# Filler products on TensorE ahead of two feed-forward layers and of attention

**Trace summary.** How to read it: one execution, slowest core, us unless ns; L and a number is a source line. 1 busy time by engine, 2 the same in 40 slices (tenths; PEclk the granted TensorE clock), 3 DMA queues, 4 the chain that set the end, 5 groups by cost and what they waited for, 6 DMA issues and landing times.

```text
span 217.2 us, 3624 instructions
## 1 busy us (share of the span) xinstructions
PE 139.5 (64%) x1005; PEld 123.1 (57%) x1005; DVE 119.6 (55%) x613; ACT 73.5 (34%) x231; POOL 94.2 (43%) x115
## 2 busy tenths in 40 slices
PE   0001529999979880968999965000049999999910
PEld 0000329999979770336877843000039999999910
DVE  1798902443547430556797898888202655546520
ACT  2019014334335220154757560401015343443400
POOL 8040077777200005788721303877500345464750
PEclk9999999999999997696999996555556999999985
DMA  4999516949998641111139601032588898886000
GB/s 127 306 373 308 158 36 227 344 113 348 153 399 326 230 125 38 46 39 39 36 111 301 170 0 51 36 111 100 221 265 294 299 322 276 260 317 244 3 5 0
DMA packets 28132, 38.85 MB, mean 179 GB/s; under 512 B 3380, under 2 KB 21721, under 8 KB 28112
## 3 DMA queue, kind: packets, MB, share of 16 engines
q1 hardware_dynamic: 23248, 31.83, 43.5%
q0 software_dynamic: 2752, 5.74, 9.9%
q10 hardware_dynamic: 2112, 1.05, 1.7%
HBM read 12.06 MB, written 9.25 MB: 98 GB/s over the span
## 4 chain that ended last, share of the span: by engine, by line
PE 46%; DVE 21%; DMA 11%; POOL 9%; issue 6%; SPq 2%; ACT 1%; POOLq 1%
PE bank L569 18%; PE bank L580 15%; POOL yin L361 4%; DMA spare<-blocks 3%; PE bank L551 2%; DVE norm L715 2%; PE bank L626 2%; DMA rows<-in_L_attn_x 2%; POOL rs L347 2%; POOL sorted L372 2%; DMA sorted<-rows,pos 2%; DVE stats L709 2%; PE bank L540 1%; DMA stage<-blocks 1%; PE bank L643 1%
## 5 line engine op out<-in xcount | busy, mean ns | idle before, releaser
L381 POOL DMA_INDIRECT out<-ybuf,xin x23 | 22.6, 984 | 32.2 <-DVE ybuf L1060 27.7
L441 ACT ACTIVATE xt<-bank 128x128 f32<-128x128 f32 x46 | 13.2, 286 | 55.3 <-PE bank L551 55.2
L354 POOL DMA_INDIRECT xin<-y,source x23 | 22.3, 968 | 20.4 <-DVE source L978 13.7
L361 POOL DMA_INDIRECT yin<-sorted,pos x16 | 16.3, 1021 | 31.2 <-DMA sorted<-ybuf 27.3
L551 PE MATMUL bank<-ident,xin 128*128 128x128 f32 x46 | 13.8, 303 | 16.4 <-DMA xin<-sorted 12.0
L1044 DVE TENSOR_SCALAR hid<-bank,blocks 128x128 f32<-128x128 f32 x32 | 9.0, 344 | 24.4 <-PE bank L569 24.4
L418 ACT ACTIVATE rows<-rows,shift,rstd 128x128 f32<-128x128 f32 x32 | 12.7, 481 | 26.7 <-DVE shift L750 26.7
L372 POOL DMA_INDIRECT sorted<-rows,pos x16 | 15.7, 980 | 13.5 <-DVE pos L851 9.1
L569 PE MATMUL bank<-xt,blocks 128*128 128x128 f32 x128 | 21.3, 321 | 0.0
L347 POOL TENSOR_TENSOR rs<-var,minus_half 128x2 f32<-128x2 f32 (+3 forms) x12 | 12.5, 1039 | 18.3 <-DVE var L727 18.1
L569 PEld LDWEIGHTS bank<-xt,blocks 128*128 128x128 f32 x128 | 19.9, 237 | 0.3 <-ACT xt L441 0.3
(11 more groups left out here) (172 smaller groups left out, 307.7 us busy)
## 6 DMA issues: line engine op xcount, KB each, us to landing
stage<-blocks SPq DMA_DIRECT2D x18, 578.0 KB, 4.0
spare<-blocks SPq DMA_DIRECT2D x12, 578.0 KB, 3.9
sorted<-empty_row SPq DMA_DIRECT2D x1, 2990.0 KB, 13.0
xin<-sorted SPq DMA_DIRECT2D x23, 130.0 KB, 3.3
blocks<-in_L_ffn_W SPq DMA_DIRECT2D x4, 512.0 KB, 7.5
blocks<-in_L_ffn_W SPq DMA_DIRECT2D x8, 256.0 KB, 8.4
sorted<-ybuf SPq DMA_DIRECT2D x23, 64.0 KB, 3.5
rows<-in_L_attn_x SPq DMA_DIRECT2D x4, 256.0 KB, 3.8
```

The costliest lines, as they stand in the source:

```text
L354: G.indirect_dma_start(xin[:, t % XIN, 0:D], None, y_d, bass.IndirectOffsetOnAxis(ap=source[:, t:t + 1].bitcast(U32), axis=0)).then_inc(xi ...
L361: G.indirect_dma_start(yin[:, j, :], None, sorted_d[0], bass.IndirectOffsetOnAxis(ap=pos[:, j:j + 1].bitcast(U32), axis=0)).then_inc(y_in[ ...
L381: G.indirect_dma_start(out_d.rearrange("b s d -> (b s) d"), bass.IndirectOffsetOnAxis(ap=xin[:, t % XIN, ID:ID + 1].bitcast(U32), axis=0), ...
L441: A.activation(xt[:, t % 3], xt_ps[t % 2], ACT.Copy).then_inc(s["xt_copied"], 1)
```

**Starting point.**

| | us |
|---|---|
| median of 3 runs | 217.26 |
| lowest and highest run | 215.46 and 217.38 |
| the profiled execution, its own time | 218.99 |
| the profiled execution, its span in the trace | 217.2 |
| TensorE busy (matmuls) | 139.5 (64%) |
| VectorE busy | 119.6 (55%) |
| GpSimd busy | 94.2 (43%) |
| ScalarE busy | 73.5 (34%) |

**Task.**

```python
def ffn(x, wr, br, W1, b1, W2, b2):
    keys = jnp.einsum('btd,d->bt', x, wr) + br
    expert_idx = jnp.mod(jnp.floor(keys).astype(jnp.int32), 8)
    out = jnp.zeros_like(x)
    for e in range(8):
        h = jax.nn.relu(jnp.einsum('btd,df->btf', x, W1[e]) + b1[e])     # 128 -> 512
        y = jnp.einsum('btf,fd->btd', h, W2[e]) + b2[e]                  # 512 -> 128
        out = jnp.where((expert_idx == e)[..., None], y, out)
    return out

def attn(x, Wq, bq, Wk, bk, Wv, bv, Wg, bg, Wo, bo):
    q, k = jax.nn.elu(x @ Wq + bq) + 1.0, jax.nn.elu(x @ Wk + bk) + 1.0  # split into 16 heads
    v = x @ Wv + bv
    kv = jnp.einsum('bhsd,bhse->bhde', k, v)
    a = jnp.einsum('bhsd,bhde->bhse', q, kv)
    return jax.nn.sigmoid(x @ Wg + bg) * a @ Wo + bo

x = x + 0.5 * ffn(layernorm(x), ...)
x = x + attn(layernorm(x), ...)
x = x + 0.5 * ffn(layernorm(x), ...)
```

**Modification.**

`run_warm`, which multiplied the identity by a block of weights, is replaced by `fill_wide`, which multiplies the identity by itself, repeated four times (512 columns of float32), into the unused bank. `fill_narrow` is one bf16 product of 256 columns. Wide products now also stand ahead of and behind `find_sources`, behind the first feed-forward, and at three places behind `rank_tokens(3)`, two of which wait for parts of the dispatch first; ahead of attention there are four in place of three. Narrow ones stand between the first products of `find_sources`.

```diff
-            def run_warm(n):
+            def fill_wide(n):
 
                 for _ in range(n):
-                    MM(bank[3][:], ident32[:], blocks[:, 0, W1:W1 + F], start=True, stop=True)
+                    MM(bank[3][:].rearrange("p (a n) -> p a n", a=4), ident32[:],
+                       ident32[:].rearrange("p (a n) -> p a n", a=1).to_broadcast([P, 4, P]), start=True, stop=True)
+
+            def fill_narrow():
+
+                MM(bank[3][:, 0:S], before[:], ones16[:], start=True, stop=True)
...
                     ins = MM(source_ps, row_hot[:, j, :], tile_hot[:, j, :], start=(j == 0), stop=(j == TT - 1))
+                    if j < TT - 4:
+                        fill_narrow()
                 ins.then_inc(source_done, 1)
...
             T(b1_ps, b1raw[:], ident32[0:E * FC, 0:E * FC]).then_inc(b1_turned, 1)
+            fill_wide(4)
             find_sources()
+            fill_wide(5)
             ffn(0)
+            fill_wide(5)
...
             pe.wait_ge(y_in[0], 16 * NORM1[0][1])
-            run_warm(3)
+            fill_wide(4)
             turn_batch(0)
...
             rank_tokens(2)
             rank_tokens(3)
+
+            fill_wide(4)
+            pe.wait_ge(dispatched[2], 16 * (PARTS[2][2] - PARTS[2][1]))
+            fill_wide(2)
+            pe.wait_ge(dispatched[3], 16 * PER_BATCH)
+            fill_wide(2)
             ffn(1)
```

**Predicted.** The prediction took both feed-forward layers to be bound by TensorE, each starting at its lower clock. Its terms, -2.8 (second layer) - 1.5 (first layer) - 0.5 (attention) + 0.5 (cost) = -4.3 us, gave 213.0 us, range 210.3 to 216.5.

**After the run.** The edit saved 0.59% of the run time.

The kernel after takes 215.83 us (median of 19 runs, 214.91 to 217.58); the kernel before, run beside it, 217.38 us (19 runs, 215.46 to 218.98). The ratio is 0.9941, with a 95% interval of 0.9921 to 0.9960: faster by 0.6%, about 1.3 us, where 4.3 us were forecast. A ratio leaves out the executions that are more than 1.5% above the fastest of their kernel, while a median is of all of them, so a ratio can differ from the quotient of two medians. The profiled execution after took 216.01 us (span 214.1), that of before 218.99 (span 217.2).

A forecast was written before the change was run, and what follows sets the result against it.

The forecast's parts named there:

- the second layer would start at the higher clock: Second feed-forward layer: fillers in TensorE's idle time ahead of it raise the clock, and the whole gain reaches the end.
- Its size, 2.8 us: Start of the second feed-forward layer: 2.8 us saved by first products and turns at the higher clock, all reaching the end.
- three first products at 0.85 us each: Start of either feed-forward layer: three first products on the path each give back about 0.85 us, the turns a little more.
- the first layer's 1.5 us: First feed-forward layer: of 2.4 us gained at its start, 1.5 us kept, since TensorE later waits on weight blocks.
- the 2.4 us of the start: Start of the first feed-forward layer: 2.4 us given back by first products and turns, before later waits on weight blocks.
- Attention's 0.5 us: Attention's first batches: the slow products around 98 us may give 0.5 us.
- The cost of 0.5 us: Source products in find_sources: the narrow fillers between them may delay them by 0.5 us.
- no wide product would hold a layer: Ahead of both layers: five wide products end before the gathered rows at 31.65, the last two fit while rows land.
- The way to the slower side: Fillers stay at the lower clock, find_sources ends about 4 us late, kernel ends near 223 us; chance of slower 0.08.

**Why the prediction was right on the side and wrong in the size.**

The forecast was 213.0 us, 4.3 us less; measured were 215.83 us, 1.3 us less by the ratio (0.9941, interval 0.9921 to 0.9960). That lies in the stated range, but it is a third of the gain, and a change within 1%, to which the forecast had given a chance of 0.18, against 0.74 for a larger gain.

**The main cause of what was gained is the start of the second layer.** With the eight wide products ahead of it alone the kernel took 215.67 us against 217.32, ratio 0.9936 (0.9898 to 0.9975), as much as the whole change. The other two parts alone gave 1.0018 (0.9983 to 1.0053, layer 1) and 1.0002 (0.9964 to 1.0040, attention).

**That the second layer would start at the higher clock, and that this would reach the end, was right.** The granted clock from 160 to 165 us is 1.00 in place of 0.50, and from the first second product to the layer's last product it took 40.65 us in the traces of all eight kernels, so every microsecond at the start is one at the end. The Trainium skill, "TensorE: Matmul & The Clock Gate", section "What's actually happening", has the lower clock as the default, which activity releases; by that rule, the trace agrees: idle time ahead of the layer stood with 0.50, and 7.49 us of products in ten, nearly all of them fillers, with 0.93 and then 1.00.

**Its size, 2.8 us, was too large.** From the first turn to the first second product it took 6.17 us before and 4.24 after, 1.9 us less; six traces without these fillers have 5.36 to 6.49, 6.03 in the mean, so the usual gain is nearer 1.8. The sum took three first products at 0.85 us each and the turns. The third of them was no longer slow throughout. The timeline of TensorE in the kernel before (start us, us, engine, line, operation, count):

```profile
163.45 1.92 PE L569 MATMUL bank<-xt,blocks 128*128 128x128 f32 x8
...
165.37 1.49 PE L569 MATMUL bank<-xt,blocks 128*128 128x128 f32 x8
```

Against 1.06 us at the higher clock the third could give back 0.4 us, not 0.85. Two things more were left out. At the higher clock the third first product waits 0.28 us, because ScalarE is still busy with the first tile's hidden layer; and the second tile's rows land 0.48 us behind the first's, which the slow first turn had hidden in the kernel before. The chain that ended last shows both in the kernel after:

```profile
157.57 2.21 DMA xin<-sorted
159.82 0.33 PE bank L560
160.15 1.06 PE bank L578 x8
161.23 0.13 ACT hid L450
161.36 0.13 issue
161.50 0.87 ACT hid L450 x3
162.37 0.17 ACT xt L441
162.59 1.16 PE bank L578 x8
```

And the length of the slow start differs from execution to execution, so one trace sized the term by one draw. The same page and section of the Trainium skill says that the point of the switch varies from run to run; by that, the traces agree: 5.36 to 6.49 us for the same products.

**The step that failed most is the first layer's 1.5 us, which I called kept in part.** The forecast said that the start would come 2.4 us sooner and that 1.5 us of it would be kept. The second product did start sooner, but by 1.3 us (18.3 us after the first ranking product, against 19.59 in the mean of four traces without fillers in that layer). One reason is again the third first product: it was 0.4 us slow in the trace that the sum was made from (1.44 us), and 0.1 us or not at all in the three others (1.06, 1.06 and 1.16). The rest of the layer then took 45.0 and 45.2 us against 43.5, and the layer ended no sooner: 63.3 and 63.5 us after the first ranking, against 63.1. With the first layer's fillers alone the kernel took 217.10 us against 217.32, ratio 1.0018.

I had cut the 2.4 us of the start to 1.5 for the 1.6 us of waits on weight blocks that the trace showed, as if those waits had a fixed length. What they have is an end that TensorE hardly moves: SyncE issues the blocks one after another, from the third gathered tile on, with ten loads for attention and the stores between them, and waited for TensorE's results for only 1.3 of 39.9 us while it did so in the kernel after. TensorE that comes sooner therefore waits longer: 2.7 us on blocks with all fillers, in place of 1.6 in the kernel before, and 2.0 us on blocks and 1.0 on a gathered tile with the first layer's fillers alone. With those ten loads moved ahead of the first block the waits on blocks were gone and the rest of the layer took 40.65 us, which shows SyncE's order of issues as their cause. But the gathered rows came later in that kernel and set its start, and it was no faster (217.08 us against 216.74, ratio 1.0018). There the clock had nothing to give in layer 1: the first second product came 21.3 us after the first ranking with the first layer's fillers and 21.4 without.

**Attention's 0.5 us isn't shown either way.** The products of the first batch's keys and values can run fast or slow (1.22 us for four). They ran fast (0.71 to 0.77) in five traces, three of them without fillers there; attention took 63.4 us in three of the five and 64.2 to 64.3 in the other two, and 64.7 to 64.9 where they ran slow. The fillers ahead of attention alone raised the mean granted clock of most executions (to 0.898 to 0.910, from 0.874 to 0.894) and measured 1.0002 (0.9964 to 1.0040).

**The cost of 0.5 us didn't come.** The source products ended 9.8 us after the first ranking product in both kernels, since they follow VectorE, which makes the sixteen matrices that they wait for in 3.66 us in both, and the narrow fillers fit between them. The forecast that no wide product would hold a layer was right too: the last ended 0.19 us before the second layer's first turn. The way to the slower side, fillers that stay at the lower clock, didn't occur: the first eight passes took 5.73 us and the next ten 4.54.

In sum: 2.8 us were 1.4 by the measured ratio (1.8 by the traces), 1.5 were 0, 0.5 can't be told from 0, and the cost of 0.5 was 0.

**What to carry to other kernels.**

Fill TensorE's idle time where the stretch behind it waits for nothing else to its end; there what the start gives reaches the end, as in the second layer (ratio 0.9936 alone). Where later inputs are issued on a schedule of their own, a faster start only lengthens the wait for them: look at when each input is issued, and at what the issuing engine waits for, not at how long the engine behind it waits now. Take more than one trace of the kernel before, when the term in question is an engine's clock at a start.

**What the runs showed of the hardware.**

In the first layer SyncE's issuing sets the pace of the weight blocks. In the kernel before it issued the last eleven blocks from 46.70 to 73.86 us, one every 2.7 us with the stores between them, and its first store at 45.57, where the first tile's second products had ended by 38.10 (37.04 and 1.06). The Trainium skill, "DMA: Bandwidth & Descriptors", section "Issuing engines are not separate DMA queues", says that the time to initiate a DMA is usually small beside the transfer, and that all engines' transfers share the DMA engines. For a single transfer the trace agrees with the first: an issue took about 0.5 us and a block 3.1 to 6.3 us to land. But issues on one engine follow each other, the ten loads took 6.5 us of it (39.03 to 45.57), and moving them removed every wait on a block. The second may be what made the gathered rows late once those loads moved beside them (a gather took 4.0 us to land in the median between 25 and 40 us, against 3.2); no run shows it, and the DMA engines were busy for 0.23 and 0.48 of the time from 25 to 30 and from 30 to 35 us.

The last store of layer 1 lands later with layer 1's fillers: from the last product to the first gather it took 3.26, 3.53 and 3.08 us in the three traces with them, and 2.63 or 2.64 in the five without. Its issue on SyncE took 0.94 us with these fillers alone, 1.22 us in the kernel after and 0.76 us with the loads moved as well, and 0.32 us before. Why TensorE's fillers some 50 us earlier should slow that issue stays open.
